# A decoder block on one core: router logits per batch row, blank dispatch rows written during the attention stages

**Trace summary.** The page is one execution under the profiler, slowest core; times in us unless marked ns, Lnnn a source line. Parts: engine busy times, 40 slices in busy tenths (PEclk is TensorE's granted clock), DMA queues, the critical chain, the costliest instruction groups (busy, mean ns, idle before and its releaser), DMA issues.

```text
span 727.0 us, 12519 instructions
## 1 busy us (share of the span) xinstructions
PE 548.6 (75%) x2901; PEld 386.1 (53%) x2902; DVE 411.4 (57%) x859; ACT 273.8 (38%) x501; POOL 231.0 (32%) x335
## 2 busy tenths in 40 slices
PE   3678989889767877767776580468999899899940
PEld 2555556555434655444554350346777677677730
DVE  3465576775614788885798557435434444632316
ACT  3234343443421354442254310235535545633313
POOL 0022332333221232330055616214434443434322
PEclk9777899999958597999997695679999999999975
DMA  6020010000000320042111216967767777655666
GB/s 239 0 68 18 16 32 17 16 16 1 17 16 12 119 103 15 14 174 87 59 57 63 77 51 246 332 202 184 178 114 189 180 178 188 164 101 105 107 159 230
DMA packets 32084, 75.30 MB, mean 104 GB/s; under 512 B 5426, under 2 KB 7092, under 8 KB 30388
## 3 DMA queue, kind: packets, MB, share of 16 engines
q0 software_dynamic: 9760, 37.75, 20.4%
q1 hardware_dynamic: 22292, 37.17, 16.1%
HBM read 44.22 MB, written 30.43 MB: 103 GB/s over the span
## 4 chain that ended last, share of the span: by engine, by line
PE 51%; DVE 15%; issue 10%; DMA 5%; ACT 5%; SPq 5%; POOL 4%; DVEq 2%; ACTq 1%; POOLq 0%
PE pair L460 8%; PE pair L462 6%; PE pair L461 6%; PE qkv_ps L460 2%; PE pair L498 2%; PE pair L850 2%; SPq L419 2%; PE qkv_ps L462 2%; PE qkv_ps L461 2%; PE pair L536 2%; DVE neg_max L960 2%; PE out_a L460 2%; DMA qT<-maxT 2%; PE pair L510 1%; PE out_b L462 1%
## 5 line engine op out<-in xcount | busy, mean ns | idle before, releaser
L1821 POOL DMA_INDIRECT sums<-y_sb,slot_rows x38 | 62.4, 1643 | 71.2 <-ACT y_sb L1669 59.4
L460 PE MATMUL pair<-w_lo,xsT_hi 128*128 (+1 forms) x160 | 68.0, 425 | 6.7 <-DVE xsT_lo L1372 6.1
L1717 POOL TENSOR_SCALAR_AFFINE_SELECT probs<-probs 128x1024 f32<-128x1024 f32 x32 | 36.0, 1126 | 94.8 <-ACT probs L1471 94.8
L462 PE MATMUL pair<-w_hi,xsT_hi 128*128 (+1 forms) x160 | 64.0, 400 | 0.0
L461 PE MATMUL pair<-w_hi,xsT_lo 128*128 (+1 forms) x160 | 63.8, 399 | 0.0
L1743 POOL TENSOR_TENSOR xprob<-xprob,xrec 128x512 f32<-128x512 f32 x32 | 33.3, 1048 | 89.8 <-DVE xrec L1095 89.7
L1379 DVE TENSOR_TENSOR z<-silu_g,pair 128x256 f32<-128x256 f32 x39 | 16.4, 421 | 76.8 <-ACT silu_g L1656 64.1
L960 DVE TENSOR_REDUCE neg_max<-pair 128x8 f32<-128x1024 f32 x32 | 39.1, 1222 | 28.6 <-PE pair L514 28.6
L1308 DVE TENSOR_TENSOR w_lo<-w_raw,w_hi (+1 forms) x72 | 45.2, 686 | 8.6 <-ACT w_hi L1602 8.6
L1471 ACT ACTIVATE probs<-pair 128x1024 f32<-128x1024 f32 x32 | 33.0, 1030 | 31.5 <-PE pair L536 31.3
L1656 ACT ACTIVATE silu_g<-pair 128x256 f32<-128x256 f32 x39 | 14.9, 383 | 71.2 <-PE pair L462 71.2
(11 more groups left out here) (332 smaller groups left out, 1388.1 us busy)
## 6 DMA issues: line engine op xcount, KB each, us to landing
w_raw<-in_experts POOLq DMA_DIRECT2D x11, 1536.0 KB, 7.3
xs_in<-dispatched SPq DMA_DIRECT2D x41, 272.0 KB, 2.9
dispatched<-blank SPq DMA_DIRECT2D x17, 272.0 KB, 3.7
x<-sums SPq DMA_DIRECT2D x16, 256.0 KB, 5.8
sums<-blank SPq DMA_DIRECT2D x10, 256.0 KB, 3.5
xT<-in_xT SPq DMA_DIRECT2D x8, 256.0 KB, 2.7
x_in<-in_x SPq DMA_DIRECT2D x8, 256.0 KB, 2.7
ctxT<-in_ctxT SPq DMA_DIRECT2D x8, 256.0 KB, 2.7
```

The costliest lines, as they stand in the source:

```text
L460: pe.matmul(out, stat_hi, mov_lo, start=start, stop=False)
L462: return pe.matmul(out, stat_hi, mov_hi, start=False, stop=stop)
L1717: pool.affine_select(out=pr, in_=pr, pattern=[[0, 2 * REP], [1, 128]], compare_op=ALU.is_ge, fill=0.0, base=0, channel_multiplier=-1).then ...
L1821: pool.indirect_dma_start(acc_dram[q], bass.IndirectOffsetOnAxis(ap=slot_rows[q][:, 0:1], axis=0), y_sb[q][:], None, compute_op=ALU.add).t ...
```

**Timings so far.**

| Item | us |
| --- | --- |
| Median of 3 runs (lowest, highest) | 740.29 (733.37, 740.97) |
| Time of the profiled execution | 728.7 |
| Its span | 727.0 |
| TensorE matmul busy | 548.6 |
| VectorE busy | 411.4 |
| ScalarE busy | 273.8 |
| GpSimd busy | 231.0 |
| Scatter into `dispatched` (L1778): 32 of them | 32.0 busy, 1.0 each |

**Task.**

```python
x = _layernorm(x + _L0_attn_ref(x, L0_attn_w_qkv, L0_attn_w_o))
x = _layernorm(x + _L0_xattn_ref(x, ctx_4096, ctx_4096, ...))
x = _layernorm(x + _L0_ffn_ref(x, ...))
# _L0_ffn_ref:
scores = jax.nn.sigmoid(x @ gate_w.T) + bias
topk_w, topk_idx = jax.lax.top_k(scores, TOPK)
topk_w = topk_w / (jnp.sum(topk_w, axis=-1, keepdims=True) + 1e-20)
cw = jnp.sum(jax.nn.one_hot(topk_idx, E, dtype=x.dtype) * topk_w[..., None], axis=1)
z = jax.nn.silu(jnp.einsum('th,eih->eti', x, Wg)) * jnp.einsum('th,eih->eti', x, Wu)
out = jnp.einsum('eti,ehi->th', z * cw.T[:, :, None], Wd)
out = out + jax.nn.silu(x @ Sg.T) * (x @ Su.T) @ Sd.T
```

**Modification.** The logits of a batch row are computed with the row's x2 as the stationary operand and 16 gate columns moving, straight into `logit_ps`, two cross-attention steps after the row (behind `cross_score(b, p, 3)`). The transposes of logits are gone. The shared expert's down products of the first half stand after the last cross-attention step, and its VectorE parts of the second half stand between the table's instructions. All 145 blocks of 128 rows of `dispatched` are blanked, 12 in each self-attention step and 49 in the cross-attention stage, ahead of the first scatter; the 16 blocks behind the regions are no longer written after routing. In the slot loop, VectorE and ScalarE read the table words after their first two instructions. Some lines of the diff (semaphores, buffers, constants, waits) are left out.

```diff
 SLOT = 128
 REGION = TOKENS + SLOT
 IDLE_ROW = NE * REGION
+BLANKS = IDLE_ROW // SLOT + 1
+PER_SELF = 12
...
         x2s_ready = sem("x2s_ready"); x2_ready = sem("x2_ready"); x2_turned = sem("x2_turned")
...
                     sp.dma_start(qT[b % 2][row:row + 2, :, :].bitcast(F32),
                                  maxT[32 * a:32 * a + 32, :].bitcast(F32)).then_inc(max_rows, 16)
 
+            def blank_rows(first, n):
+
+                for k in range(first, first + n):
+                    sp.dma_start(xs_dram[SLOT * k:SLOT * (k + 1), :], blank[:]).then_inc(blanked, 16)
...
                 if 0 < b < B - 1:
                     sp.wait_ge(y1_ready, b)
                     load_x(b + 1, (b + 1) % 2)
+                blank_rows(PER_SELF * b, PER_SELF)
 
...
-            with sp.Fori(1, B // 2) as i:
+            left = PER_SELF * B
+            for i in range(1, B // 2):
                 load_ctx(i * 2, 0)
                 load_ctx(i * 2 + 1, 1)
-
-            sp.wait_ge(blank_ready, 1)
-            sp.dma_start(xs_dram[IDLE_ROW:IDLE_ROW + SLOT, :], blank[:]).then_inc(padded, 16)
+                if i < 3:
+                    half = (BLANKS - PER_SELF * B + 1) // 2
+                    blank_rows(left, min(half, BLANKS - left))
+                    left += half
+
             sp.dma_start(acc_dram[0][TOKENS:TOKENS + SLOT, :], blank[:, 0:D]).then_inc(base_stored, 16)
             for b in range(B + 1):
                 sp.dma_start(acc_dram[1][128 * b:128 * (b + 1), :], blank[:, 0:D]).then_inc(base_stored, 16)
 
             for b in range(HB):
                 store_base(b)
-            sp.wait_ge(pads_ready, 1)
-            with sp.Fori(0, NE // 4) as i:
-                rows = [sp.value_load(pad_row[0:1, bass.ds(i * 4 + j, 1)], min_val=0, max_val=IDLE_ROW - SLOT) for j in range(4)]
-                for row in rows:
-                    sp.dma_start(xs_dram[bass.ds(row, SLOT), :], blank[:]).then_inc(padded, 16)
             sp.wait_ge(tables_ready, 1)
-            sp.wait_ge(padded, 16 * (NE + 1))
             sp.wait_ge(scattered, 16 * TOPK * B)
...
+                if b == HB:
+                    pe.wait_ge(rows_ready, 1)
...
             def cross_step(b, p):
 
                 first, final = isinstance(b, int) and b == 0, isinstance(b, int) and b == B - 1
+                if b == HB + 1:
+                    pe.wait_ge(sh_silu_done, 1)
                 cross_score(b, p, 2)
+                if b == HB + 1:
+                    pe.wait_ge(logit_exp, 1)
                 if not final:
                     context(b + 1, 1 - p)
                 if not final:
                     cross_q(b + 1)
+                if b == HB + 1:
+                    pe.wait_ge(sh_silu_done, FC)
                 cross_score(b, p, 3)
+                if 1 < b != HB + 1:
+                    if not final:
+                        pe.wait_ge(ctx_copied, 2 * b + 4)
+                    logits(b - 2)
                 if not final:
                     keys_values(b + 1)
+                if b == HB + 1:
+                    pe.wait_ge(sh_z_ready, FC)
                 turn_xprob(b, 0)
                 turn_xprob(b, 1)
                 cross_pv(b, p, 0)
             cross_score(0, 0, 1)
 
 
...
-            def logits(half):
-                pe.wait_ge(x2T_lo_ready, HB * (half + 1))
-                if half == 0:
+            def logits(b):
+                pe.wait_ge(x2T_lo_ready, b + 1)
+                if b == 0:
                     pe.wait_ge(gate_lo_ready, 1)
+                elif b == HB:
+                    pe.wait_ge(logit_exp, 1)
+                k = b % HB
                 for c in range(KC):
-                    last = split_product(qkv_ps[0:NE, 0:HB * 128], gate_hi[:, c], gate_lo[:, c],
-                                         x2T_hi[:, c].rearrange("f b s -> f (b s)"), x2T_lo[:, c].rearrange("f b s -> f (b s)"), c == 0, c == KC - 1)
+                    last = split_product(logit_ps[:, NE * k:NE * (k + 1)], x2T_hi[:, c, k], x2T_lo[:, c, k], gate_hi[:, c], gate_lo[:, c], c == 0, c == KC - 1)
                 last.then_inc(logits_done, 1)
-
-            def turn_logits(half):
-                pe.wait_ge(logitT_ready, half + 1)
-                for k in range(HB):
-                    m = pe.transpose(qkv_ps[:, NE * k:NE * (k + 1)], logitT[:, 128 * k:128 * (k + 1)], ident[0:NE, 0:NE])
-                m.then_inc(logits_turned, 1)
...
-            def shared_gate_up(half, f):
-
-                for j, (bank_, first_) in enumerate(((score[f], sh_gate_done), (turn[f], sh_up_done))):
-                    for c in range(KC):
-                        w = slice(FF * j + 128 * f, FF * j + 128 * (f + 1))
-                        last = split_product(bank_[:], w_hi[:, SETS - 1, c, w], w_lo[:, SETS - 1, c, w],
-                                             x2T_hi[:, c].rearrange("f b s -> f (b s)"), x2T_lo[:, c].rearrange("f b s -> f (b s)"), c == 0, c == KC - 1)
-                    last.then_inc(first_, 1)
+            def shared_gate_up(f, j):
+
+                for c in range(KC):
+                    w = slice(FF * j + 128 * f, FF * j + 128 * (f + 1))
+                    last = split_product((score, turn)[j][f][:], w_hi[:, SETS - 1, c, w], w_lo[:, SETS - 1, c, w],
+                                         x2T_hi[:, c].rearrange("f b s -> f (b s)"), x2T_lo[:, c].rearrange("f b s -> f (b s)"), c == 0, c == KC - 1)
+                last.then_inc((sh_gate_done, sh_up_done)[j], 1)
...
             def shared_down(half, k):
-                if k > 1:
-                    pe.wait_ge(base_ready, HB * half + k - 1)
+
                 for f in range(FC):
                     t_ = slice(128 * k, 128 * (k + 1))
-                    last = split_product((out_a, out_b)[k % 2][:], shT_hi[:, f, t_], shT_lo[:, f, t_], w_hi[:, SETS - 1, KC + f], w_lo[:, SETS - 1, KC + f], f == 0, f == FC - 1)
+                    last = split_product(shared_out[half][k][:], shT_hi[:, f, t_], shT_lo[:, f, t_], w_hi[:, SETS - 1, KC + f], w_lo[:, SETS - 1, KC + f], f == 0, f == FC - 1)
                 last.then_inc(sh_down_done, 1)
 
...
-                    turn_columns()
-                pe.wait_ge(shT_lo_ready, FC * (half + 1))
-                for k in range(HB):
-                    shared_down(half, k)
-                pe.wait_ge(base_ready, HB * (half + 1))
-
-            cross_step(0, 0)
-            with pe.Fori(0, HB // 2) as i:
-                cross_step(i * 2 + 1, 1)
-                cross_step(i * 2 + 2, 0)
-            route_half(0)
+            for b in range(HB + 1):
+                cross_step(b, b % 2)
+            pe.wait_ge(values_ready, HB + 2)
+            pe.wait_ge(ctx_copied, 2 * HB + 4)
+            logits(HB - 1)
+            pe.wait_ge(xo_lo_ready, HB + 1)
+            pe.wait_ge(xq_lo_ready, HB + 2)
+            pe.wait_ge(xsub_done, 4 * (HB + 1) + 2)
+            pe.wait_ge(sh_lo_ready, WCH)
+            for f in range(FC):
+                shared_gate_up(f, 0)
+                shared_gate_up(f, 1)
+            ranks(0)
+
             for b in range(HB + 1, B):
                 cross_step(b, b % 2)
             cross_m(B - 1)
+            pe.wait_ge(shT_lo_ready, FC)
+            shared_down(0, 0)
+            logits(B - 2)
+            pe.wait_ge(xsub_done, 4 * B)
+            shared_down(0, 1)
             turn_x2(B - 1)
-            route_half(1)
-
+            pe.wait_ge(xprobT_ready, 4 * B)
+            shared_down(0, 2)
+            logits(B - 1)
+            pe.wait_ge(y2_ready, B)
+            shared_down(0, 3)
+            shared_gate_up(0, 0)
+            shared_gate_up(0, 1)
+            pe.wait_ge(base_ready, 2)
+            shared_gate_up(1, 0)
+            ranks(1)
+            pe.wait_ge(base_ready, 3)
+            shared_gate_up(1, 1)
+            pe.wait_ge(shT_lo_ready, 2 * FC)
+            pe.wait_ge(base_ready, HB)
+            for k in range(HB):
+                shared_down(1, k)
+            turn_columns()
 
             def turn_slot(t, q):
...
             pe.wait_ge(tables_ready, 1)
+            pe.wait_ge(base_ready, B)
             turn_slot(0, 0)
...
                     link(dve.scalar_tensor_tensor(out=e_score[:], in0=one, scalar=MASKED, in1=left, op0=ALU.mult, op1=ALU.add))
-                    if j == 1:
-                        meanwhile()
+                    if j == 1 and half == 0:
+                        shared_z(0, 0)
+                        shared_z_low(0, 0)
                 link(dve.tensor_scalar(chosen[:], e_score[:], MASKED / 10, None, ALU.is_lt))
                 link(dve.tensor_copy(chosen_bf[:], chosen[:]))
                 for k in range(HB):
             def slot_tables():
...
-
-                link(dve.tensor_tensor(pad_f[:], count[0:1], region[0:1], ALU.add))
-                dve.tensor_copy(pad_row[:], pad_f[:]).then_inc(pads_ready, 1)
+                shared_z(1, 0)
```

(142 more changed lines are left out.)

**Estimate beforehand.** The prediction took a serial passage, with TensorE mostly waiting from the end of cross-attention to the first slot load, as the bound. Gains 11 + 6 + 9 - 4 = 22 us gave 718 us, range 700 to 734.

**Outcome.** Faster: a run takes 3.9% less time than it did.

The changed kernel took 705.15 us (median of 4 runs, 704.55 to 707.25), the kernel before 736.83 us (median of 4, 731.86 to 740.97). The ratio is 0.961, with a 95% interval of 0.9568 to 0.9651: the change is 3.9% faster, 29 us of 737. The kernels of the experiments were timed in later rounds, in which the kernel before took 733.75 and 733.26 us and the changed kernel was not timed again. A difference to its 705.15 us therefore carries up to about 3 us of drift, and ratios to the kernel before are given too.

The account below looks back on a forecast made before the run.

Parts of the forecast that it names:

- The blanking out of the tail: Row numbers to first slot load: 34 us falls to 24 with blank blocks written earlier, a gain of 10 to 11.
- The last choice: Before the last row numbers: one row's logits instead of four, no 3 us stall for the shared expert; 6 us gained.
- The first half's routing: In cross-attention, held from 333 to 361 us: moving down products and three rows' logits out gives back about 9 us.
- The cost of logits inside the steps: In five steps, next keys delayed up to 1 us each; with two late VectorE weight chunks, about 4 us lost.
- The cost of writing 39 MB early: In eight self-attention steps, row transfers queue behind twelve blank blocks: 40 us lost, about 758 us; slower by over 1%: 0.09.
- The slot loop I expect unchanged.: The slot loop, after the first slot load: no change in its time was expected.

Follow-up runs that it names:

- the router's part alone: Changed kernel with the early blanking undone and the table-word reads back at the start of a slot step: 727.75 us, ratio to before 0.9912.

**Why the prediction held, and the step that failed.**

The main cause of the measured outcome: three gains of about 10 us each. The blank blocks left the wait between routing and the slot loop (23.3 to 24.1 us from row numbers to first slot load in the four kernels with early blanking, 34.1 to 35.7 in the four without it), and 2 to 3 us of that came back in the landing of the first rows. The table words left the way of `z` in the slot steps: from the first `z` of the loop to the last the three kernels with both engines' reads mid-step need 198.1 to 200.9 us, the four with both at the start 209.0 to 210.7. And the routing became shorter by 16 us, of which about 4 were lost again in the cross-attention steps before it. Undone one at a time, the blanking cost 9.7 us and the reads 11.4; the router's part alone was worth 6.

The prediction was 718 us with a range of 700 to 734, a gain of 22 us; measured were 705.15 us and 29 to 32 us. Its sum counted the blanking and the routing and nothing for the reads. The changed kernel with the reads put back to the start of a slot step is just that: it gained 17 us (716.51 against 733.75, interval of the ratio 12 to 21 us), about 5 us less than the sum. So the sum was somewhat too high for what it counted, and the reads that it left out gave 11 to 12 us more. The two errors partly cancel, which is luck, and the range was wide enough for either. The prediction also counted from 740.29 us, the median of three runs, where the kernel before took 733 to 737 later. Point by point:

- The blanking out of the tail, said to give 10 to 11 us: right, 34.1 us became 24.0, and the end of the wait is the last scatter, as predicted. Not predicted: 2.4 us come back at once, as the first slot's rows then land in 5.15 us instead of 2.77. In all four kernels with early blanking a load of 1,536 KB of weights is issued 3 us ahead of the slot load and the rows land in 4.8 to 5.5 us; in the four others it is issued 14 us ahead, and they land in 2.6 to 2.8. That this load slows the landing is thus likely, but no run moved it alone. In the kernel before with early blanking alone, 5 to 6 us of the 10.8 were left.
- The last choice, said to give 6 us: 6.9 (22.2 us to 15.3 from the last turned x2 to the row numbers). With logits of one row in place of four, the choice starts 2.5 us behind the turned x2, where it was 6.8; the stall of 3.3 us for the shared expert is gone, and one instruction of the shared expert (0.7 us) came in.
- The first half's routing, said to give 9 us: 8.9 to 9 in the traces (85.9 us to 76.9 from the turned x2 of the fourth row to that of the last). Of these, 8.1 lie in the passage with the routing itself, from the fourth row to the fifth (45.5 us to 37.4).
- The cost of logits inside the steps, up to 1 us in each of five, put with the late weight chunks at 4 us: about right as a sum, wrong in its place. The five kernels with the new routing needed 100.8 us on average from the end of self-attention to the fourth row, the three with the old one 96.5. Single profiles spread by 4 to 5 us, but one step does not: from the third row's turned x2 to the fourth's it is 22.0 to 22.6 us in the five and 18.7 to 19.1 in the three (the step before it 16.9 and 16.4).
- The cost of writing 39 MB early, feared as 40 us: not there. TensorE's waits for the row transfers of self-attention were 3.6 us before and 3.7 after. The stage ended 8 us later in the profile of the changed kernel, but three kernels that blank nothing there ended it at 239.2, 239.6 and 240.6 us, and the ones that do at 240.7 to 242.1: about 1 us. The early 234.0 us of the kernel before is for the most part one step at a higher granted clock, shown below.
- The step that failed: "The slot loop I expect unchanged." The loop gave 8.2 us between the two profiles (227.6 to 219.4) and 8.9 us where the reads alone were moved in the kernel before. This is the term that is missing from the sum. The rows to see it by were there: in the profile of the kernel before VectorE's `z` waits 76.8 us, of which 64.1 for the silu, and the waits of the loop give 12.7 us in 11 cases to "issue", time in which VectorE waited for nothing but its own queue; in the changed kernel `z` has no such wait in the loop. A step whose sum of waits has a share of "issue" ahead of a short instruction on the chain is a place to look for reads of registers.

Why the place matters: with the reads behind `z` and the low part of x, VectorE's queue does them while these two wait and run. In the changed kernel the chain has

```profile
562.46 0.04 DVEq L1399
...
562.65 0.07 DVEq L1430
...
562.75 0.55 DVEq L1430
563.30 0.01 DVE z L1409
563.31 0.61 DVE xsT_lo L1402
```

where L1430 is a read whose pieces here run from 562.65 to 563.30; `z` runs from 562.90 to 563.31, under it. The Trainium skill, "Perfetto Trace Analysis", section "DVE / Act Engine Instruction (TENSOR_ADD, Activation, etc)", says that the sequencer of VectorE or ScalarE is free for the next instruction as soon as one is pushed into a wait queue; the two lines agree. The Trainium skill, "DMA: Bandwidth & Descriptors", section "Latency and other measured facts", gives about 600 ns as the floor of a tensor load; the measurement is lower: in the kernel with both engines' reads put back to the start of a step, the load itself took 0.30 us in each of VectorE's two reads on the chain, and the whole reads, with the register instructions around the load, 0.58 and 0.68 us.

**What to carry to other kernels.**

- A read of a table word into a register was free where its engine would wait anyway and cost its full time, 1.3 us for two here, where the engine came late. Put it behind the instructions that the next engine waits for, and look for it under "issue" in the waits. Do so on every engine of the loop: with ScalarE's reads mid-step and VectorE's at the start, the loop took 240.2 us, longer than with both at the start (231.3), as both engines' reads then stood on the chain.
- Writes that don't depend on the data can go into a stage with an idle DMA: 96 blocks (26 MB) in a stage with 8% DMA share cost about 1 us, 49 more in cross-attention cost nothing that the traces show, and together they took 10 us out of a serial tail. Ask then what runs beside the next part: the first slot's rows landed 2 to 3 us later, close behind a load of weights.
- Gains read from stretches need not show in the time of each part alone: alone, the blanking gave 5.9 us, the routing 6.0 and the reads 7.6, together 19.5 of the 29 to 32 that the change gave. The interval of each is 2.5 to 4.5 us to either side, so a part of the difference may be noise; where the rest comes from no run shows.

**What the runs showed of the hardware.**

The same step of self-attention ran at different granted clocks, whatever the DMA did. The step from the seventh to the eighth row transfer, in the kernel before with the reads alone moved (nothing blanked there): stretch, us, busy time (and count) of PE, PEld, DVE, ACT, POOL, granted clock, DMA share, GB/s:

```profile
182.40:205.70 23.30, 19.59 (x104) 10.55 (x105) 12.19 (x22) 7.83 (x14) 5.18 (x6) 0.71 0.05 13
```

The same step in the changed kernel:

```profile
183.80:207.10 23.30, 20.10 (x107) 10.56 (x105) 12.19 (x22) 7.82 (x14) 5.18 (x6) 0.71 0.42 157
```

and in the kernel before:

```profile
181.70:199.60 17.90, 14.44 (x106) 7.94 (x105) 12.19 (x22) 7.60 (x13) 5.18 (x6) 1.00 0.07 17
```

The first two took 23.3 us at a clock of 0.71, with a DMA share of 0.05 and of 0.42; the kernel before took 17.9 us at 1.00. In the two other kernels that blank nothing there the step took 21.7 us at 0.76, in the other kernels with early blanking 23.2 at 0.71. A clock of 1.00 is the 2.4 GHz level; 0.71 is a mean over time at either level. The difference of 5.4 us between the two profiles is thus there without any blanking, and only the other kernels' profiles told that; an effect of the blanking of up to 1.6 us in this step is not excluded. What lowers the clock there no run shows. At the two levels one matmul of 512 columns follows the other by 0.43 and 0.23 us in the chains; the Trainium skill, "TensorE: Matmul & The Clock Gate", section "Wait — 56ns, not 53.3ns?", gives 426.7 ns at 1.2 GHz and 215.7 ns at 2.4 GHz for it, which agrees at the lower level and nearly so at the higher.

The length of a register read was not fixed. In the changed kernel the load of a table word took at least 0.30 us on VectorE and 0.27 on ScalarE, and up to 1.02 on either. The median of VectorE's first load of a step was 0.48 us there, where the read stands behind queued instructions, and 0.31 with the reads at the start of a step. What lengthens a load no run shows.
